# A gated stack of four attention and four feed-forward blocks: first transfers in four groups, some setup work moved behind the first norms, a new table of places and 325 unread matmuls

## The chip, the cores and the metric

One core of a Trainium2 chip. The metric is device time in microseconds of one execution: 457.86 us is the median of three runs before the change (455.61, 457.86, 459.02). "PE" is the matmul engine TensorE, "PEld" its weight loads, "DVE" is VectorE, "ACT" ScalarE, "POOL" GpSimd, and "SP" the SyncE queue that issues every DMA of this kernel.

## What is computed

Eight batches of 128 tokens with 128 features pass through eight residual steps, four of attention kind and four of feed-forward kind; each adds `tanh(gate) * block(layernorm(x))` to `x`.

```
x = x + tanh(g_xattn[0]) * L0_xattn(layernorm(x), ctx, ctx, Wi, Wf, gn)   # gated linear attention, 8 heads
x = x + tanh(g_ffn[0])   * L0_ffn(layernorm(x), Wg, W_in, W_out)          # 8 experts, top 2, capacity 320
x = x + tanh(g_xattn[1]) * L1_xattn(layernorm(x), ctx, W, b)              # linear in x plus mean of ctx
x = x + tanh(g_ffn[1])   * L1_ffn(layernorm(x), w_gate, w_up, w_down)     # 16 bit activations, global maxima
x = x + tanh(g_xattn[2]) * L2_xattn(layernorm(x), ctx, ...)               # masked, then cross attention, 16 heads
x = x + tanh(g_ffn[2])   * L2_ffn(layernorm(x), router_w, w13, w2)        # 8 experts, top 2
x = x + tanh(g_xattn[3]) * L3_xattn(layernorm(x), ctx, ctx, ...)          # cross attention, 16 heads
x = x + tanh(g_ffn[3])   * L3_ffn(layernorm(x), gate_W, W1, W2, ...)      # 8 experts of 64, top 2, and a shared one
```

In the first block each head's forget gate is `log_sigmoid(concat(x, ctx, ctx) @ Wf + bf)`, summed up along the tokens; its input gate is `concat(x, ctx, ctx) @ Wi + bi`. All eight batches' gates are needed before the decay matrices can be formed.

## The kernel before

The token dimension lies on the 128 partitions, one batch after another along the free dimension, and everything stays on the chip. The work is written as stages of items, mostly one item for each of the 8 batches: `x0_norm`, `x0_z`, `x0_t`, `x0_gate` make the normalised rows, their transpose and the gate columns; `x0_forget` (one item) makes the running sums; `x0_split` to `x0_group` are the first attention; `f0_*` the first experts; `x1_*`, `f1_*`, `a_*`, `b_*`, `f2_*`, `c_*`, `f3_*` follow. Two stages prepare things beside that: `split0` and `split2` cut expert weights into two halves of 16 bits, `ctx_kv` projects the context.

**Order.** The table `PLACE` gives each item of each stage a number, and `schedule()` sorts by it. All engines walk this one list, each doing its own part of an item; so the table is the order of work on every engine at once, and an engine that waits holds back everything behind it in the list. `Banks` hands out the eight PSUM banks in the same order.

**Unread matmuls.** `WARM` names items before which PE issues so many matmuls of 128x128 weights by 512 columns into the bank that the item is about to write. Nobody reads them. They stand ahead of the item's own waits (lines 735 to 739; line 739 is the helper `one`, which other matmuls use too). Before the change they use `identb` as weights and `maskT` as columns, and the first three stand at `x0_stack` item 0. There are 226.

**The start.** SP issues the list `loads` in order (line 580): `x`, `ctx` (tile `c`), the two gate weights (tile `wif`), four small broadcast rows and the router weight `wg0`, the first experts' `win`, seven broadcast rows, `wout`, and the rest. Each load counts up a semaphore of its group; an engine waits for a whole group. `x` and `c` form the group "x"; gate weights, `ifb`, `tg` and `wg0` form the group "x0".

- PE (line 760 on) waits for the identity and for "x", transposes `c` in two banks (line 765), waits for "x0", transposes the gate weights (line 770).
- ACT (line 1140 on) first waits for "x0" and takes `tanh` of the gates `tg` (line 1142), then makes the 16 bit identities (1144, 1145), then copies the transposes out (line 1137, a helper for all copies).
- DVE (line 1434 on) fills two stacks of 2048 words with zeros (`ast`, `mst`), small fills, then waits for "x" and makes the statistics of each batch (1360, 1362) and the normalised rows (1368).
- POOL (line 602 on) makes identities and masks, then 1/sqrt for each batch (line 598). At `x0_norm` item 4 it waits for the copied gate weights and adds their two context parts (line 730); PE's gate matmuls (800 for the context part, 802 for the `x` part) wait for that.

`x0_split` item 0 has more fills on DVE (lines 1448 to 1450), and there POOL waits for the mean of the context (`cm`, line 1540, made by DVE at `x0_gate` item 7), for the group "rows", and for `tanh`.

`split0` item 0 stands right behind `x0_forget`; there ACT waits for the groups "win" and "wout", and all further ACT work stands behind it.

## Time and profile before

| | |
|---|---|
| median of three runs | 457.86 us (455.61 to 459.02) |
| the profiled execution | 460.25 us, span 458.3 us from first to last instruction |
| busy, share of the span | PE 90%, DVE 82%, ACT 70%, POOL 49%, weight loads 58% |
| granted TensorE clock, mean | 0.975 of 2.4 GHz, as far as it is recorded |
| DMA | 11.31 MB, nearly all before 35 us and between 87 and 105 us |

The profile divides the span by instruction: start, duration, engine, line, operation, tile, and in brackets how long the engine stood idle before it and what ended that. Matmuls are pipelined, so that a busy PE need not be at its peak pace, and a matmul's duration holds its passage through the array. The granted clock is drawn from records of its changes; ahead of the first record the profile prints 1.00 for want of one, so at the start of the span a matmul's duration is the better witness.

### The profile page before, as it was taken

Reading aid. Unit: us, or ns where it says so; the run is one execution under the profiler, and the core shown is the slowest. Engines: PE = TensorE matmul, PEld = TensorE weight load, DVE = VectorE, ACT = ScalarE, POOL = GpSimd, SP = SyncE. Lnnn points to the kernel's source line nnn. Section 1 sums busy time; section 2 is a strip of 40 time slices with the busy share of each in tenths; the row PEclk is TensorE's granted clock in tenths of the full one; section 3 lists DMA queues with packets and bytes.
Section 4 is the critical chain, followed back from the end, with each engine's and each line's share of the span. In section 5 each row is a group of like instructions: output and inputs, shape, how many; then the busy total and the mean of one; then the engine's idle time right before and its main releaser. Section 6 shows DMA issues by size and latency. Waiting matters only on the chain.

```text
span 458.3 us, 11770 instructions
## 1 busy us (share of the span) xinstructions
PE 410.3 (90%) x4345; PEld 264.0 (58%) x4345; DVE 374.3 (82%) x1060; ACT 322.6 (70%) x675; POOL 223.8 (49%) x322
## 2 busy tenths in 40 slices
PE   1868998899999889937999999999989999999995
PEld 1745554556657654526656777775655666767442
DVE  7447999867979988878978998999998789898633
ACT  1369878755665347874899999887468579999360
POOL 6425779935566769112456521254675755212000
PEclk9999999999999989986999999999999999999898
DMA  5870000390000000000000000000000000000001
GB/s 178 264 69 20 1 1 2 103 249 2 1 1 1 2 0 1 1 0 0 2 3 1 4 4 3 3 2 1 3 0 2 2 2 1 4 2 3 0 1 47
DMA packets 26005, 11.31 MB, mean 25 GB/s; under 512 B 16359, under 2 KB 22877, under 8 KB 25949
## 3 DMA queue, kind: packets, MB, share of 16 engines
q1 hardware_dynamic: 25948, 10.56, 9.3%
q8 instruction: 36, 0.59, 0.5%
q14 instruction: 21, 0.16, 0.1%
...
## 4 chain that ended last, share of the span: by engine, by line
PE 49%; DVE 27%; ACT 11%; issue 6%; POOL 3%; DMA 2%; SPq 1%; DVEq 0%; ACTq 0%
PE psum L739 15%; PE psum L925 6%; PE psum L911 3%; PE psum L910 3%; PE psum L912 3%; DVE qs L1753 3%; POOL work L679 3%; DVE stats L1360 2%; PE psum L1020 2%; DVE z L1368 2%; PE psum L1006 2%; PE psum L1110 2%; DVE at L1654 2%; PE psum L1062 2%; DVE work L1642 2%
## 5 line engine op out<-in xcount | busy, mean ns | idle before, releaser
L598 POOL TENSOR_TENSOR rstd<-mv,mhalf 128x1 f32<-128x1 f32 x88 | 48.9, 559 | 111.3 <-DVE mv L1362 110.9
L679 POOL TENSOR_TENSOR work<-work 128x512 f16<-128x512 f32 x64 | 74.6, 1190 | 34.9 <-ACT work L1198 34.9
L739 PE MATMUL psum<-maskT,identb 128*128 128x512 bf16 x226 | 65.9, 389 | 2.0 <-DVE t L1564 2.0
L1753 DVE TENSOR_REDUCE qs<-psum 128x4 f16<-128x512 f32 x96 | 59.6, 688 | 3.8 <-PE psum L1020 3.4
L1248 ACT ACTIVATE work<-psum 128x512 f32<-128x512 f32 x64 | 37.2, 594 | 27.9 <-PE psum L912 26.5
L1137 ACT ACTIVATE phase<-psum 128x1024 f16<-128x1024 f16 (+2 forms) x60 | 51.0, 878 | 7.0 <-PE psum L739 5.3
L925 PE MATMUL psum<-wout,work 128*128 128x128 f16 x768 | 48.3, 220 | 4.1 <-POOL work L679 2.6
L1198 ACT ACTIVATE work<-work 128x512 f16<-128x512 f32 x64 | 38.7, 627 | 18.7 <-DVE work L1642 12.1
L925 PEld LDWEIGHTS psum<-wout,work 128*128 128x128 f16 x768 | 45.0, 98 | 9.9 <-POOL work L679 4.8
L1319 ACT ACTIVATE phase<-psum 128x512 f32<-128x512 f32 x96 | 50.2, 632 | 0.6 <-PE psum L739 0.2
L910 PE MATMUL psum<-zTh,split 128*128 128x512 f16 x128 | 49.0, 383 | 0.3 <-POOL zTl L684 0.3
L911 PE MATMUL psum<-zTl,split 128*128 128x512 f16 x128 | 49.0, 383 | 0.0
L912 PE MATMUL psum<-zTh,split 128*128 128x512 f16 x128 | 48.9, 382 | 0.0
L1642 DVE TENSOR_TENSOR work<-work,psum 128x512 f32<-128x512 f32 x64 | 41.8, 679 | 8.1 <-PE psum L912 4.7
L1654 DVE SCALAR_TENSOR_TENSOR at<-psum,gate,at 128x128 f32<-128x128 f32 x112 | 31.2, 341 | 5.7 <-PE psum L925 5.6
L739 PEld LDWEIGHTS psum<-maskT,identb 128*128 128x128 bf16 x226 | 21.5, 102 | 18.2 <-DVE t L1564 3.1
L1137 ACT ACTIVATE zT<-psum 128x128 f32<-128x128 f32 x64 | 18.0, 291 | 19.5 <-PE psum L752 19.0
L666 POOL TENSOR_TENSOR split<-stage_f,split 128x512 f16<-128x512 f32 x16 | 18.9, 1180 | 18.6 <-ACT split L1183 18.6
L1368 DVE TENSOR_SCALAR z<-x,mv,rstd 128x128 f32<-128x128 f32 x64 | 24.8, 392 | 2.6 <-POOL rstd L598 2.5
L660 POOL TENSOR_SCALAR_AFFINE_SELECT phase<-phase 128x512 f32<-128x512 f32 x32 | 19.3, 632 | 14.2 <-ACT phase L1319 14.2
L739 PE MATMUL psum<-phase,late 128*32 128x128 f32 x768 | 26.0, 276 | 0.2
L739 PEld LDWEIGHTS psum<-phase,late 128*32 128x32 f32 x768 | 19.4, 109 | 4.2 <-ACT phase L1319 1.0
(340 smaller groups left out, 937.3 us busy)
## 6 DMA issues: line engine op xcount, KB each, us to landing
...
x<-in_x SPq DMA_DIRECT2D x1, 512.0 KB, 4.2
c<-in_ctx SPq DMA_DIRECT2D x1, 512.0 KB, 5.6
...
```

Source lines behind the costliest of these rows:

```text
L598: ch.do(pool.tensor_tensor(rstd[:, col:col + 1], mv[:, col, 1:2], mhalf[:, 0:1], ALU.pow), sem("rstd_ready"))
L679: ch.do(pool.tensor_tensor(hidl[:, n % 2, k, :], act[:, n % 2, k, :], hidh[:, n % 2, k, :], ALU.subtract), sem("hid_low"))
L739: return mm_(out, a, b_, start=True, stop=True)
L910: mm_(u, winh[stage[:2]][:, e, f:f + P], xh, start=True, stop=False)
L911: mm_(u, winh[stage[:2]][:, e, f:f + P], xl, start=False, stop=False)
L912: last = mm_(u, winl[stage[:2]][:, e, f:f + P], xh, start=False, stop=True)
L925: last = mm_(u[:, j * D:(j + 1) * D], h_[:, n % 2, k, j * P:(j + 1) * P], wout16[:, w_, e, k, :], start=(k == 0 and i == 0), stop=(k == 1 ...
L1137: ch.do(A(out, view(u), ACT.Copy), banks.freed(stage, b, name))
L1319: ch.do(A(pT[:, n % 2, j, :, :], u, ACT.Exp, scale=scale), banks.freed(stage, b, f"t{j}"))
L1642: ch.do(tt(act[:, n % 2, k, :], act[:, n % 2, k, :], u, ALU.mult), free_of(stage, b, f"g{k}"))
L1654: ch.do(stt(acc[:, bb, :], ps, s, acc[:, bb, :], ALU.mult, ALU.add), fr)
L1753: ch.do(v.tensor_reduce(groups(qs[:, b, :, 3 * DA:3 * DA + 1], 4)[:, j], u, AX.X, ALU.max, negate=True), free_of(stage, b, f"s{j}"))
```

## The change

Six edits.

1. The group "x" is divided into "x" (`x` alone) and "c"; the gate weights get a group "wif" of their own; the two rows of the first norm's gain and shift get a group "gn" and are issued ahead of `win`, the other five rows stay behind it. The waits follow: DVE's first norm waits for "x" alone, PE's transposes for "c" and "wif".
2. `tanh` on ACT moves from the first instruction to `x0_gate` item 4, with its wait for "x0".
3. On DVE the fill of `mst` and of the empty parts of `q0` and `k0`, and the ones of `ast` and `mst`, move from the setup to `x0_split` item 0. ACT and POOL still wait for their signal `stack_zeros` there; ACT's part gets a wait for "c".
4. PE waits for the 16 bit identities ahead of everything, and the unread matmuls read `identb` four times over as columns in place of `maskT`.
5. `WARM` has 325 in place of 226. Counted along the order: up to and with `x0_stack` item 0, 39 (3 before); from there to `f0_t` item 0, 54 (42); to the first `f0_up`, 34 (15); to the last `f0_down`, 15 (18); to `f1_scale`, 37 (32); to `f1_down` item 0, 74 (48); behind it 72 (68).
6. `PLACE` is another table for all stages. At the start it has six norms ahead of the first `x0_z`, `x0_split` item 0 ahead of `x0_z` items 4 to 7, and item 1 ahead of `x0_z` 7. Between the two maxima `f1_gate` and `f1_prod` stand four items of `ctx_kv` in place of six, and three more before `f1_out`.

```diff
--- before.py
+++ after.py
@@ PLACE
-    "x0_norm": [1, 2, 3, 5, 7, 9, 11, 13], "x0_z": [4, 6, 8, 10, 12, 19, 24, 25],
-    "x0_t": [14, 15, 20, 21, 26, 28, 29, 32], "x0_gate": [16, 17, 22, 23, 27, 31, 33, 34],
-    "x0_split": [18, 30, 39, 45, 47, 53, 59, 66], "x0_forget": [35], "split0": [36, 72, 81, 94, 95, 103, 105, 107],
...
-    "ctx_kv": [194, 245, 246, 247, 248, 249, 250, 254], "w8": [196, 224, 232],
-    "f1_gate": [244], "scale_rows": [231], "f1_prod": [252], "f1_out": [253],
...
+    "x0_norm": [1, 2, 3, 4, 5, 6, 8, 15], "x0_z": [7, 9, 10, 14, 19, 20, 21, 27],
+    "x0_t": [11, 13, 18, 23, 26, 28, 29, 31], "x0_gate": [12, 17, 22, 25, 30, 32, 33, 34],
+    "x0_split": [16, 24, 39, 41, 45, 50, 63, 69], "x0_forget": [35], "split0": [36, 83, 89, 97, 98, 102, 103, 110],
...
+    "f1_up": [230, 231, 232, 233, 236, 237], "f1_gate": [239], "ctx_kv": [240, 241, 243, 244, 246, 249, 251, 253],
+    "f1_prod": [245], "scale_rows": [247], "f1_out": [252], "f1_down": [254, 255, 257, 259, 261, 264, 269, 275],
...
@@ WARM
-    ("x0_stack", 0): 3, ("x0_value", 0): 2, ("x0_back", 0): 1, ("x0_score", 2): 1, ("x0_back", 1): 1,
...
-    ("x1_out", 5): 3, ("x1_t", 7): 1, ("f1_t", 2): 5, ("f1_t", 3): 1, ("f1_t", 4): 4, ("f1_t", 7): 3,
-    ("f1_scale", 0): 1, ("f1_up", (0, 0)): 4, ("f1_gate", 0): 5, ("ctx_kv", 1): 6, ("ctx_kv", 4): 8,
-    ("ctx_kv", 5): 5, ("ctx_kv", 6): 7, ("f1_prod", 0): 4, ("f1_out", 0): 8, ("ctx_kv", 7): 1, ("x2_t", 0): 1,
...
+    ("setup", 0): 8, ("x0_gate", 0): 6, ("x0_t", 1): 2, ("x0_t", 2): 4, ("x0_t", 3): 2, ("x0_t", 4): 3,
+    ("x0_t", 7): 1, ("x0_forget", 0): 8, ("x0_stack", 0): 5, ("x0_score", 0): 3, ("x0_score", 1): 2,
+    ("x0_stack", 2): 1, ("x0_value", 1): 4, ("x0_back", 0): 2, ("x0_score", 2): 2, ("x0_stack", 3): 2,
+    ("x0_value", 2): 3, ("x0_stack", 4): 3, ("x0_value", 3): 3, ("x0_score", 4): 5, ("x0_back", 3): 1,
...
+    ("f1_t", 3): 7, ("f1_t", 6): 2, ("f1_t", 7): 3, ("w8", 2): 1, ("f1_up", (0, 0)): 5, ("f1_gate", 0): 1,
+    ("ctx_kv", 0): 4, ("ctx_kv", 1): 7, ("ctx_kv", 2): 8, ("ctx_kv", 3): 8, ("f1_prod", 0): 8, ("ctx_kv", 4): 6,
+    ("ctx_kv", 5): 7, ("ctx_kv", 6): 6, ("f1_out", 0): 8, ("f1_down", 0): 5, ("f1_down", 3): 1, ("a_stack", 4): 1,
...
@@ -518,16 +522,17 @@
 
         loads = [
             ("x", x[:, :, :], t["x"].rearrange("b p d -> p b d")),
-            ("x", c[:, :, :], t["ctx_1024"].rearrange("b p d -> p b d")),
-            ("x0", wif[0:H0, :], t["L0_xattn_Wi_w"]),
-            ("x0", wif[H0:2 * H0, :], t["L0_xattn_Wf_w"]),
+            ("c", c[:, :, :], t["ctx_1024"].rearrange("b p d -> p b d")),
+            ("wif", wif[0:H0, :], t["L0_xattn_Wi_w"]),
+            ("wif", wif[H0:2 * H0, :], t["L0_xattn_Wf_w"]),
             ("x0", ifb[:, 0:H0], t["L0_xattn_Wi_b"].partition_broadcast(P)),
             ("x0", ifb[:, H0:2 * H0], t["L0_xattn_Wf_b"].partition_broadcast(P)),
             ("x0", tg[:, 0:4], t["g_xattn"].partition_broadcast(P)),
             ("x0", tg[:, 4:8], t["g_ffn"].partition_broadcast(P)),
             ("x0", wg0[:, :], t["L0_ffn_Wg"]),
+        ] + [("gn", rows[:, i, :], t[n].partition_broadcast(P)) for i, n in enumerate(vecs) if n.startswith("L0_")] + [
             ("win", win, t["L0_ffn_W_in"].rearrange("e h f -> h e f")),
-        ] + [("rows", rows[:, i, :], t[n].partition_broadcast(P)) for i, n in enumerate(vecs)] + [
+        ] + [("rows", rows[:, i, :], t[n].partition_broadcast(P)) for i, n in enumerate(vecs) if not n.startswith("L0_")] + [
             ("wout", wout[:, :, :, :], t["L0_ffn_W_out"].rearrange("e (c p) h -> p e c h", p=P)),
             ("l1", w1[:, :], t["L1_xattn_W"]),
             ("l1", wq8[:, 0, :, :], t["L1_ffn_w_up"].rearrange("(c p) d -> p c d", p=P)),
@@ -633,7 +638,7 @@
                         ch.do(pool.memset(rank[:, :, e:e + 1], float(NE - e)), sem("route_consts") if e == NE - 1 else None)
                 elif stage == "x0_split":
                     if b == 0:
-                        loaded(pool, "x")
+                        loaded(pool, "c")
                         pool.wait_ge(sem("stack_zeros"), 1)
 
                     cb = c[:, b, :].rearrange("p (h d) -> p h d", h=H0)
@@ -645,7 +650,7 @@
                     ch.do(pool.tensor_tensor(v0[:, b, 0:H0 * n0].rearrange("p (h d) -> p h d", h=H0)[:, :, 0:D0], cb,
                                              bc(cm[:, b * H0:(b + 1) * H0].unsqueeze(2), [P, H0, D0]), ALU.subtract), sem("v0_ready"))
                     if b == 0:
-                        loaded(pool, "rows")
+                        loaded(pool, "gn")
                         pool.wait_ge(sem("tg_ready"), 1)
                         i = vecs.index("L0_xattn_gn_w")
                         ch.do(pool.tensor_scalar(rows[:, i:i + 2, :], rows[:, i:i + 2, :], tg[:, 0:1], None, ALU.mult))
@@ -753,18 +758,20 @@
 
             for stage, b in order:
 
+                if stage == "setup":
+                    pe.wait_ge(sem("ident_ready"), 1)
+                    pe.wait_ge(sem("ident16_ready"), 2)
                 for _ in range(WARM.get((stage, b), 0)):
                     u = banks.take(pe, stage, b, psum_units(stage, b)[0])
-                    one(u, identb[:, :], maskT[:, :, :].rearrange("p h q -> p (h q)"))
+                    one(u.rearrange("p (h q) -> p h q", h=4), identb[:, :], bc(identb[:, :].unsqueeze(1), [P, 4, P]))
                 if stage == "setup":
-                    pe.wait_ge(sem("ident_ready"), 1)
-                    loaded(pe, "x")
+                    loaded(pe, "c")
                     for i in range(2):
                         u = banks.take(pe, "setup", 0, f"ctx{i}")
                         for j in range(4):
                             last = tr(u[:, j * P:(j + 1) * P], c[:, 4 * i + j, :], ident[:, :])
                         banks.fill(last, "setup", 0, f"ctx{i}")
-                    loaded(pe, "x0")
+                    loaded(pe, "wif")
                     u = banks.take(pe, "setup", 0, "gate_w")
                     for j in range(3):
                         last = tr(u[:, j * 2 * H0:(j + 1) * 2 * H0], wif[:, j * D:(j + 1) * D], ident[0:2 * H0, 0:2 * H0])
@@ -1138,14 +1145,15 @@
 
             for stage, b in order:
                 if stage == "setup":
-                    loaded(act_, "x0")
-                    ch.do(A(tg[:, :], tg[:, :], ACT.Tanh), sem("tg_ready"))
                     act_.wait_ge(sem("ident_ready"), 1)
                     ch.do(A(ident16[:, :], ident[:, :], ACT.Copy), sem("ident16_ready"))
                     ch.do(A(identb[:, :], ident[:, :], ACT.Copy), sem("ident16_ready"))
                     for i in range(2):
                         copy_free(stage, b, f"ctx{i}", cT[:, 4 * i:4 * i + 4, :], lambda u: u.rearrange("p (b q) -> p b q", b=4))
                     copy_free(stage, b, "gate_w", wifT[:, :, :], lambda u: u[:, 0:6 * H0].rearrange("p (i g) -> p i g", i=3))
+                elif stage == "x0_gate" and b == HALF:
+                    loaded(act_, "x0")
+                    ch.do(A(tg[:, :], tg[:, :], ACT.Tanh), sem("tg_ready"))
                 elif stage == "w1":
                     u = banks.get(act_, stage, b, "bq")
                     ch.do(A(bias32[:, 7, :], u[0:2, 0:D], ACT.Copy), banks.freed(stage, b, "bq"))
@@ -1165,6 +1173,7 @@
                 elif stage == "x0_split":
 
                     if b == 0:
+                        loaded(act_, "c")
                         act_.wait_ge(sem("stack_zeros"), 1)
                     cb = c[:, b, :].rearrange("p (h d) -> p h d", h=H0)
                     kk = k0[:, b % 2, :, :]
@@ -1430,13 +1439,7 @@
             for stage, b in order:
                 if stage == "setup":
 
-                    for st_ in (ast, mst):
-                        ch.do(v.memset(st_.rearrange("p h s -> p (h s)").bitcast(F32), 0.0))
-                    ch.do(v.memset(q0[:, :, :, 3 * D0:SLOT0], 0.0))
-                    ch.do(v.memset(k0[:, :, :, 3 * D0:SLOT0], 0.0), sem("stack_zeros"))
-                    ch.sync()
-                    ch.do(v.memset(ast[:, :, 3:6], 1.0))
-                    ch.do(v.memset(mst[:, :, 0:3], 1.0))
+                    ch.do(v.memset(ast.rearrange("p h s -> p (h s)").bitcast(F32), 0.0))
                     ch.do(v.memset(magic[:, :], MAGIC))
                     ch.do(v.memset(unmagic[:, :], -MAGIC))
                     ch.do(v.memset(stats[:, :, :, 6:8], 0.0))
@@ -1445,6 +1448,13 @@
                     ch.do(v.memset(ones[:, :], 1.0), sem("ones_ready"))
                 elif stage == "x0_split":
                     if b == 0:
+
+                        ch.do(v.memset(mst.rearrange("p h s -> p (h s)").bitcast(F32), 0.0))
+                        ch.do(v.memset(q0[:, :, :, 3 * D0:SLOT0], 0.0))
+                        ch.do(v.memset(k0[:, :, :, 3 * D0:SLOT0], 0.0), sem("stack_zeros"))
+                        ch.sync()
+                        ch.do(v.memset(ast[:, :, 3:6], 1.0))
+                        ch.do(v.memset(mst[:, :, 0:3], 1.0))
                         ch.do(v.memset(qs[:, :, :, 3 * DA:4 * DA], 0.0))
                         ch.do(v.memset(ks[:, :, :, 3 * DA + 1:4 * DA], 0.0))
                         ch.do(v.memset(ks[:, :, :, 3 * DA:3 * DA + 1], 1.0), sem("stacks_filled"))
```

## Rows read from the trace of the kernel before

**Rows 1.** The page, busy time of each engine over the whole span.

```profile
PE 410.3 (90%) x4345; PEld 264.0 (58%) x4345; DVE 374.3 (82%) x1060; ACT 322.6 (70%) x675; POOL 223.8 (49%) x322
```

**Rows 2.** The chain that ended last, 0 to 60 us: start, duration, what.

```profile
4.70 7.29 DMA wg<-in_L_ffn_Wg
...
14.21 0.58 PE psum L800 x2
...
22.53 2.87 issue
...
29.95 0.40 ACT wout L1182
```

**Rows 3.** Instructions in order of time, 0 to 16 us, chosen lines.

```profile
1.29 1.76 DVE L1434 MEMSET work<- 128x2048 f32 x1 [1.29 <-PEq L1823]
...
6.90 0.29 DVE L1360 BATCH_NORM_STATS2 stats<-x 128x6 f32<-128x128 f32 x1 [0.57 <-DMA c<-in_ctx]
...
7.01 1.94 PE L765 MATMUL psum<-ident,c 128*128 128x128 f32 x8 [7.01 <-DMA c<-in_ctx]
...
7.34 0.25 DVE L1360 BATCH_NORM_STATS2 stats<-x 128x6 f32<-128x128 f32 x1
...
11.55 0.48 DVE L1448 MEMSET qs<- 128x512 uint32 x1
...
13.18 0.48 DVE L1379 CAST phase<-z 128x256 f16<-128x256 f32 x1 [0.20 <-issue]
...
14.60 0.35 DVE L1368 TENSOR_SCALAR z<-x,mv,rstd 128x128 f32<-128x128 f32 x1 [0.62 <-POOL rstd L598]
```

**Rows 4.** Stretches: bounds, length, busy time by engine, clock, DMA share, GB/s.

```profile
7.00:8.00 1.00, 0.99 (x5) 1.00 (x6) 0.92 (x5) 0.00 (x0) 0.49 (x1) 1.00 0.03 1
```

**Rows 5.** DMA issues: what, queue, size, us from issue to landing.

```profile
x<-in_x SPq DMA_DIRECT2D x1, 512.0 KB, 4.2
...
wout<-in_L_ffn_W_out SPq DMA_DIRECT2D x1, 0.5 KB, 11.1
```

**Rows 6.** PE's matmuls by shape, 0 to 32.2 us and 33 to 90 us.

```profile
L739 PE MATMUL psum<-maskT,identb 128*128 128x512 bf16 x3 | 1.5, 626 | 0.0
...
L739 PE MATMUL psum<-maskT,identb 128*128 128x512 bf16 x72 | 20.1, 380 | 2.0 <-DVE t L1564 2.0
```

**Rows 7.** Instructions in order of time, 12 to 30 us, chosen lines.

```profile
12.76 0.86 SPq L580 DMA_DIRECT2D wout<-in_L_ffn_W_out  x1
...
16.53 1.21 DVE L1540 TENSOR_REDUCE cm<-c 128x64 f32<-128x1024 f32 x1
...
22.57 0.23 DVE L1498 TENSOR_TENSOR gi<-psum,ifb 128x64 f32<-128x64 f32 x1 [4.60 <-PE psum L802]
...
23.21 0.26 ACT L1201 ACTIVATE ga<-ga 128x64 f32<-128x64 f32 x1 [1.89 <-DVE ga L1503]
...
23.49 1.28 ACT L1203 ACT_TABLE_LOAD   x1
...
28.05 1.46 PE L739 MATMUL psum<-maskT,identb 128*128 128x512 bf16 x3
```

**Rows 8.** Stretches of 10 us, columns as in rows 4.

```profile
70.00:80.00 10.00, 8.68 (x47) 4.46 (x45) 9.26 (x22) 9.44 (x26) 9.64 (x14) 1.00 0.01 2
...
90.00:100.00 10.00, 10.00 (x70) 5.71 (x68) 7.64 (x19) 4.11 (x8) 4.13 (x5) 0.83 1.09 320
```

**Rows 9.** Instructions in order of time, 183 to 216 us, chosen lines.

```profile
193.72 1.67 PE L739 MATMUL psum<-maskT,identb 128*128 128x512 bf16 x7
...
196.53 3.01 ACT L1137 ACTIVATE stage_f<-psum 128x512 f32<-128x512 f32 x6
...
199.91 3.43 ACT L1269 ACTIVATE work<-phase,q_inv 128x512 int16<-128x512 f32 x4
...
208.89 0.80 PE L739 MATMUL psum<-ident,mx 128*128 128x128 f32 x2 [9.71 <-DVE mx L1722]
...
209.47 0.63 PE L739 MATMUL psum<-maskT,identb 128*128 128x512 bf16 x1
```

More of the change, by code:

```diff
@@ new lines @@
+    "a_exp": [291, 298, 305, 316, 325, 336, 350, 361], "a_av": [297, 304, 315, 324, 335, 352, 363, 367],
+    "b_kv": [300, 308, 319, 328, 339, 356, 369, 381], "a_back": [301, 310, 323, 337, 344, 358, 374, 385],
+    "a_wt": [307, 317, 329, 340, 349, 371, 378, 388], "a_wo": [313, 326, 334, 348, 355, 376, 387, 393],
+    "a_norm": [314, 332, 346, 353, 360, 382, 391, 398], "b_qt": [322, 341, 354, 362, 375, 389, 397, 412],
+    "b_q": [330, 345, 359, 366, 380, 395, 401, 420], "b_stack": [343, 357, 365, 373, 399, 404, 408, 429],
@@ new lines @@
+    "b_max": [351, 364, 368, 379, 403, 409, 418, 433], "b_again": [370, 372, 394, 405, 415, 419, 438, 450],
+    "b_exp": [377, 384, 402, 417, 423, 432, 443, 460], "b_av": [383, 390, 410, 421, 434, 435, 453, 468],
+    "b_back": [386, 400, 414, 426, 445, 448, 463, 478], "b_wt": [392, 407, 422, 436, 449, 458, 471, 482],
+    "b_wo": [396, 411, 428, 441, 452, 461, 477, 486], "b_norm": [406, 424, 437, 446, 457, 464, 488, 493],
+    "b_ft": [413, 427, 440, 451, 465, 476, 490, 497], "b_f": [416, 431, 442, 456, 472, 485, 495, 504],
[7 rows of a table added]
@@ new lines @@
+    "c_stack": [544, 552, 569, 576, 591, 604, 612, 617], "c_max": [550, 560, 575, 580, 601, 610, 616, 621],
+    "c_again": [556, 566, 581, 590, 609, 615, 622, 634], "c_exp": [564, 571, 585, 599, 614, 619, 628, 640],
+    "c_av": [574, 578, 595, 607, 620, 623, 635, 645], "c_back": [586, 588, 602, 613, 627, 631, 641, 648],
+    "c_wt": [589, 596, 608, 625, 633, 644, 650, 654], "c_wo": [593, 606, 618, 629, 638, 647, 653, 657],
+    "f3_z": [600, 624, 630, 637, 642, 649, 659, 661], "f3_t": [626, 632, 636, 639, 652, 656, 660, 662],
@@ L134 @@
+    "f3_route": [643, 663], "f3_up": [646, 664], "f3_gt": [651, 665], "f3_gate": [655, 667], "f3_down": [658, 668],
+    "f3_back": [666, 669],
 }
```

37 lines of the change are left out of this document (11 added, 26 removed), and 55 rows, old and new, of tables (PLACE, WARM).

## The prediction

> **What bounds the kernel.** I read the busy times first, then the chain of waits from the start, the instructions of the first 30 us in order of time, the DMA traffic under them, matmul durations by shape, and last the places where the new unread matmuls fall. PE is busy 410.3 of 458.3 us [rows 1], so 48 us are all the idle time in which 99 further unread matmuls can hide. In 70 to 80 us four engines share the bound (PE 8.68, DVE 9.26, ACT 9.44, POOL 9.64 of 10 [rows 8]): a microsecond saved ahead of that is kept only if all four start earlier, and extra work inside it is not free.
>
> The start is the one place with a long single cause. The chain leaves SP at 4.70 us and waits 7.29 us for the router weight, the last of group "x0" [rows 2]. PE had transposed `c` from 7.01 on [rows 3], but ACT, whose first instruction is `tanh`, could copy nothing out before 12.0, and the gate weights sit in the same group. Yet in 7 to 8 us the queues moved 1 GB/s [rows 4]: `x`, `c` and the gate weights, issued first, must have been in by then. After that PE alone carries the chain through the gates of the eight batches, from 14.21 to 22.53 us [rows 2].
>
> Why are the gates slow? A 512-column matmul takes 626 ns ahead of 32 us and 380 ns after 33 [rows 6]. The three unread ones at 28.05 take 1.46 us, so (1.46 - 0.63) / 2 = 0.42 us for each further one, against (1.67 - 0.38) / 6 = 0.215 for the seven at 193.72 [rows 6, 7, 9]. So PE was at the lower of its two levels, 1.2 GHz, for the whole start, though it looks busy, and at 2.4 GHz behind the dense columns that begin at 28 us.
>
> **The start, step by step**, in the new order with durations of the old trace.
>
> *DVE.* `x` lands 4.2 us after its issue (0.79, the start of the queue's list), at 5.0 [rows 5]; the fill left ahead of it, 1.76 us from 1.29 [rows 3], and small ones end well before. So the first norm starts at 5.0 instead of 6.90. A norm costs 7.34 - 6.90 = 0.44, a `z` 0.35 [rows 3]: eight norms and four `z` end at 5.0 + 3.5 + 1.4 = 9.9. Now come the moved fills, which had lain under the transfers: 1.76 for `mst` and, an estimate from the fill of 0.48 [rows 3] by size, 0.8 for four small ones: 2.5, with `stack_zeros` at about 12. The old fills take 13.18 - 11.55 = 1.6, the first split 0.8 [rows 3], to 14.8. `z` 4 to 6, split 1 and `z` 7: 1.05 + 0.6 + 0.35, to 16.8. The context mean, 1.21 + 0.2 [rows 7], to 18.2. Then DVE can take the gates; before, it stood waiting for PE until 22.57 [rows 7].
>
> *PE and ACT.* The eight unread matmuls of the setup take at most 8 x 0.42 = 3.4 us and end before `c` if the identities are there by 3.5; POOL and ACT make these first. `c` comes at 6.9 and its transposes take 1.94 at most [rows 3]. From the old landing at 12.0 to the first gate 2.2 us passed [rows 2], with copies, weight transposes and POOL's addition in them; half of the copies now lie beside the transposes, so the gates may start near 10.5. The six unread ones ahead of them take 1.3 us at 2.4 GHz, about as long as that wait. Eight batches took 8.3 us at 1.2 GHz [rows 2], half of it at 2.4; the twelve unread ones among them add 2.6. PE would need 6.8 us, to 17.3, but for batch 4 it waits for `z` 4 (15.2), for batch 7 for `z` 7 (16.8), and ends near 18. Gates on DVE at **18.3**, 4.3 us earlier.
>
> *What is queued behind the new waits.* On ACT the copies for batches 2 and 3 stand behind `stack_zeros` at 12; PE reaches them no earlier. POOL waits at the same place, but as before its next work needs the context mean, at 18. `tanh` waits for "x0" at about 16.5; that landed at 12.0 [rows 2]: nothing. Behind it are the copy for batch 7 and the exponential of the gates. POOL's scaling of the gain rows needs `tanh` and "gn", both earlier than the mean. SP issues two more rows ahead of `win`, which ACT needs only behind `x0_forget`.
>
> A table load could come with the moved `tanh`, as ACT's first function is now a copy. The exponential at 23.21 needed none after `tanh` and copies, the logarithm 1.28 us [rows 7]: between 0 and 1.28; I take 0, the row of the same functions. The Trainium skill ("ScalarE: Activation LUTs", What ACT_TABLE_LOAD costs) puts a switch at about 2.66 us, drain included, so by it a load would make the sum 1.4 us worse than by the row. No row here shows such a drain.
>
> *Behind the gates.* `x0_forget` runs as before, 7.4 us from 22.57 to 29.95 [rows 2, 7], its small matmuls at the higher level (-0.4, an estimate: five small matmuls, each under 0.1 shorter). Its eight unread ones, 1.7 us, lie in the 2.87 us in which PE waits for the logarithm [rows 2]. Start: -4.3 - 0.4 = **-4.7 us**. Then ACT needs `wout`, at 25.3; it landed at 12.76 + 11.1 = 23.9 [rows 5, 7], 1.4 us of slack. With two rows now ahead of `win` it may come later; bounds -4.7 and 0.
>
> **f1.** Ahead of `f1_prod` ACT copies six items of `ctx_kv` (3.01 us from 196.53) and starts its next scaling only at 199.91 [rows 9]. Four items are 1.0 us less, one weight split of 0.4 more [rows 2] comes in front: -0.6. PE then waits 9.71 us, up to 208.89, and the unread matmul at 209.47 takes 0.63, the lower level [rows 9]. The new order puts three items and 27 unread matmuls there, some 3 us (an estimate, twice ACT's 0.5 for each copy) and 27 x 0.215 = 5.8, so PE should stay at 2.4 GHz; only the first matmul group behind gains, about 0.6, then DVE sets the pace. Ahead of `f1_prod` two items go and five unread ones come, 1.1 us: about even, no delay. Together **-1.2**, from -1.6 to +1.
>
> **The other unread matmuls, the new places.** Between `x0_stack` 0 and the first `f0_up` are 31 more, 6.7 us of PE; its idle time in 70 to 80 is 1.3 us [rows 8]. Between 0 and +6.7; I take **+0.8**, nearer the idle end, as the other three engines are fuller there. The stretch 90 to 100 has a clock of 0.83 with PE busy throughout [rows 8]: 1.7 us lost there, behind a wait for the routing that stays; 0, from -1.7 to +1.7. For the rest of the table no row shows a term: 0, from -3 to +3. `identb` streams as many columns as `maskT`: 0, and no row shows a gain or loss by data.
>
> **Sum.** -4.7 - 1.2 + 0.8 = -5.1 on the profiled 460.25 us (span 458.3 and 1.95 around it): 455.1. That execution stands 2.4 above the median of 457.86; from the median, 452.7.
>
> **Rivals.**
> - *Slower: the clock stays low over the gates.* For it: PE looked busy from 14 to 22 us and stayed at 1.2 GHz. The unread ones then cost 0.42 each: gates from 10.5 + 6 x 0.42 = 13.0 take 8.3 + 12 x 0.42 = 13.3, to 26.3, 3.8 us later than before; eight ahead of the sums take 3.4 in place of 2.87 idle. About +4.3, less 1.2 of f1, plus 2 where the other 31 also meet a lower level: 463. Against: dense columns from 3 to 9 us, and dense columns at 28 did raise it. It decides if unread matmuls beyond 10 us still go at 0.42. Chance 0.09.
> - *The clock rises, and falls again while PE waits for `z` 4.* The trace has such a fall behind the wait before 208.89 [rows 9]. Batches 4 to 7 then take 4 x 1.04 + 4 x 0.42 = 5.8 us from 15.2, to 21.0; start -1.9, sum -2.3: 455.5. Chance 0.10. The Trainium skill ("TensorE: Matmul & The Clock Gate", HAM oscillation) has this rule, that waits between bursts bring the throttle back; row 208.89 agrees for a wait of 10 us, and none shows one of 2.
> - *The start is saved and spent again*: the full engines of 70 to 80 us, or the 31 matmuls on PE's chain, or worse places, give back 2 to 5 us. 454.7 to 457.7. Chance 0.22.
> - *`wout` is the floor*: landing behind 25.3, each microsecond costs one; at 28, 455.4. Chance 0.05.
> - *The forecast*, 447 to 454: chance 0.54.
>
> **Numbers.** One per cent, 4.6 us, is what can be told from no change. Below 453.3 us: 0.47, the most of the forecast. Above 462.4: 0.11, the first rival and mishaps of the table. Within: 0.42, the rest. The range 446 to 459.5 takes in a saved clock drop and the good end of the table (-1.7 - 3 - 2) and, above, all rivals but the first.
>
> **What would show it.** Right: first norm near 5.0, unread matmuls of 380 ns before 10 us, `gi` near 18.3, ACT's first `wout` split near 25 without a DMA ahead, full clock at 209. Wrong: 626 ns among the gates; `gi` behind PE; a DMA as releaser at `split0`; idle PE at 40 to 90 us gone, but `f0_up` no earlier.

## The result: 0.6% slower, the start saved and more than spent again

| kernel | median | ratio to before, 95% interval |
|---|---|---|
| before, 20 runs on the same chip | 457.70 us (455.21 to 460.59) | 1 |
| after, 20 runs | 460.73 us (456.7 to 465.58) | 1.0061 [1.0041, 1.0080] |

The forecast was 452.7 us, and the time lies 1.2 above the top of its range. The third rival came true, "the start is saved and spent again", at a higher price than it was given. The profiled execution of after took 461.02 us with a span of 458.9, close to its median. The ratio leaves out the three slowest runs of after (464.7 to 465.6 us), which have the lowest granted clock.

**The start came as forecast.** Instructions of after in order of time, 3 to 26 us, chosen lines (columns as in [rows 3]):

```profile
3.29 3.57 PE L744 MATMUL psum<-identb 128*128 128x512 bf16 x8 [3.29 <-ACT identb L1150]
...
4.97 0.29 DVE L1369 BATCH_NORM_STATS2 stats<-x 128x6 f32<-128x128 f32 x1 [1.71 <-DMA x<-in_x]
...
8.79 1.46 PE L744 MATMUL psum<-identb 128*128 128x512 bf16 x6
...
16.26 0.21 ACT L1156 ACTIVATE tg<-tg 128x8 f32<-128x8 f32 x1
...
18.12 0.22 DVE L1508 TENSOR_TENSOR gi<-psum,ifb 128x64 f32<-128x64 f32 x1 [0.31 <-PE psum L809]
...
25.64 0.42 ACT L1191 ACTIVATE wout<-wout 128x256 f16<-128x256 f32 x1 [0.29 <-DMA wout<-in_L_ffn_W_out]
```

The first norm starts at 4.97 (6.90 in [rows 3]), the six unread matmuls at 8.79 run at the higher level, `tanh` at 16.26 brings no table load, the gates reach DVE at 18.12 (22.57 in [rows 7]; forecast 18.3), and ACT's first `wout` split starts at 25.64 (29.95 in [rows 2]; forecast 25.3). There `wout` itself is the last to come, by 0.29 us.

**At the first expert matmuls nothing is left.** PE of after, 71 to 77 us:

```profile
71.57 0.60 PE L744 MATMUL psum<-identb 128*128 128x512 bf16 x2
73.43 0.33 PE L757 MATMUL psum<-ident,z 128*128 128x128 f32 x1 [1.26 <-DVE z L1377]
75.07 0.33 PE L757 MATMUL psum<-ident,z 128*128 128x128 f32 x1 [1.31 <-DVE z L1377]
75.24 0.59 PE L744 MATMUL psum<-identb 128*128 128x512 bf16 x2
75.67 0.38 PE L917 MATMUL psum<-zTh,split 128*128 128x512 f16 x1
...
76.39 0.63 PE L917 MATMUL psum<-zTh,split 128*128 128x512 f16 x1
```

L757 is the transpose of the rows `z` (`f0_t`), L917 the first `f0_up`. It starts at 75.67, and at 75.43 before. PE waits twice for `z` of items 6 and 7, and the matmuls from 76.2 to 79.7 run at the lower level (0.63 for 0.38). Busy time of the engines of after, 70 to 80 us (columns as in [rows 4]):

```profile
70.00:80.00 10.00, 7.43 (x29) 3.02 (x28) 8.26 (x11) 9.39 (x24) 10.00 (x14) 0.83 0.00 0
```

Against [rows 8], PE fell from 8.68 to 7.43, and POOL rose from 9.64 to a full 10.00. So PE is the waiter here: it waits for DVE's `z`, and DVE for POOL's `rstd`. POOL of after, 65 to 75 us:

```profile
65.30 0.43 POOL L689 TENSOR_TENSOR zTl<-zT,zTh 128x128 f16<-128x128 f32 x1
65.69 1.16 POOL L671 TENSOR_TENSOR split<-stage_f,split 128x512 f16<-128x512 f32 x1
66.80 0.67 POOL L674 TENSOR_TENSOR wout<-wout 128x256 f16<-128x256 f32 x1
67.43 0.56 POOL L603 TENSOR_TENSOR rstd<-mv,mhalf 128x1 f32<-128x1 f32 x1
67.97 1.68 POOL L730 TENSOR_TENSOR hr<-hv,mhalf 128x8 f32<-128x8 f32 x1
69.62 0.44 POOL L689 TENSOR_TENSOR zTl<-zT,zTh 128x128 f16<-128x128 f32 x1
70.02 1.30 POOL L671 TENSOR_TENSOR split<-stage_f,split 128x512 f16<-128x512 f32 x1
71.28 0.72 POOL L674 TENSOR_TENSOR wout<-wout 128x256 f16<-128x256 f32 x1
71.97 0.42 POOL L689 TENSOR_TENSOR zTl<-zT,zTh 128x128 f16<-128x128 f32 x1
72.35 0.55 POOL L603 TENSOR_TENSOR rstd<-mv,mhalf 128x1 f32<-128x1 f32 x1
72.87 0.42 POOL L689 TENSOR_TENSOR zTl<-zT,zTh 128x128 f16<-128x128 f32 x1
73.26 0.56 POOL L603 TENSOR_TENSOR rstd<-mv,mhalf 128x1 f32<-128x1 f32 x1
```

Two items of `split0` (L671 and L674) stand ahead of the last two `rstd`, for which `z` 6 and 7 wait. `f0_up` (0,0) needs the first four `z` alone, whose last low half (`zTl`) is there at 73.3; the new table puts it behind `f0_t` 6 and 7, and so it waits until 75.67. All of PE is 93% busy (90% in [rows 1]), and 99 further unread matmuls are in that:

```profile
PE 425.0 (93%) x4444; PEld 269.7 (59%) x4444; DVE 374.9 (82%) x1060; ACT 321.7 (70%) x675; POOL 224.4 (49%) x322
```

### The profile page after: what moved, and what is told of

Read it like the earlier page. It is cut to its first block, busy times and chain, and to the rows that moved or that the text cites. A ratio compares the mean times of both kernels' runs of the same rounds, so it can differ in the third digit from the quotient of the medians.

```text
span 458.9 us, 11970 instructions
## 1 busy us (share of the span) xinstructions
PE 425.0 (93%) x4444; PEld 269.7 (59%) x4444; DVE 374.9 (82%) x1060; ACT 321.7 (70%) x675; POOL 224.4 (49%) x322
## 4 chain that ended last, share of the span: by engine, by line
PE 37%; DVE 20%; ACT 6%; issue 4%; POOL 2%; DVEq 0%; ACTq 0%
PE psum L744 15%; DVE qs L1763 5%; PE psum L932 2%; DVE at L1664 2%; PE psum L1027 2%; PE psum L917 2%; PE psum L919 2%; PE psum L918 2%; PE psum L1069 2%; DVE stats L1369 2%; PE psum L1117 2%; POOL work L684 2%; PE psum L1023 2%; PE psum L751 1%; PE psum L1013 1%
## 5 line engine op out<-in xcount | busy, mean ns | idle before, releaser
L744 PE MATMUL psum<-identb 128*128 128x512 bf16 x325 | 93.0, 391 | 4.6 <-ACT identb L1150 3.3
L917 PE MATMUL psum<-zTh,split 128*128 128x512 f16 x128 | 49.6, 387 | 0.5 <-DVE work L1652 0.5
L744 PEld LDWEIGHTS psum<-identb 128*128 128x128 bf16 x325 | 31.4, 103 | 30.7 <-issue 6.2
L919 PE MATMUL psum<-zTh,split 128*128 128x512 f16 x128 | 49.4, 386 | 0.0
L1377 DVE TENSOR_SCALAR z<-x,mv,rstd 128x128 f32<-128x128 f32 x64 | 23.4, 374 | 3.6 <-POOL rstd L603 3.4
L665 POOL TENSOR_SCALAR_AFFINE_SELECT phase<-phase 128x512 f32<-128x512 f32 x32 | 19.3, 631 | 11.1 <-ACT phase L1328 11.0
L919 PEld LDWEIGHTS psum<-zTh,split 128*128 128x128 f16 x128 | 12.7, 100 | 15.7 <-issue 1.1
```

The lines of the kernel that those rows point to most:

```text
L744: return mm_(out, a, b_, start=True, stop=True)
L917: mm_(u, winh[stage[:2]][:, e, f:f + P], xh, start=True, stop=False)
L919: last = mm_(u, winl[stage[:2]][:, e, f:f + P], xh, start=False, stop=True)
```

## The experiments

"Last `x`" is the start of DVE's addition for item 7, the end of the first attention; it, "`f0_up`" and "`f0_down`" (the first of each) are starts in us in the profiled execution. Each comes from one execution, and a stretch in which the clock fell is longer, so these columns are read by several kernels at once. "New" is the changed kernel's, "old" that of before. "Early" is the order up to and with `f0_t` 7, "late" all behind it. All but the first row have the edits of the start. The theories by their letters: A, the place of `f0_up` behind `f0_t` 6 and 7; B, full engines (POOL) as a floor in 70 to 80 us; C, the unread matmuls on PE's chain; D, the later places; E, POOL's splits ahead of the last norms; F, E and seven unread matmuls hiding one another.

| kernel | order early, late | unread | ratio [95%] | last `x` | `f0_up` | `f0_down` |
|---|---|---|---|---|---|---|
| before | old, old | 226 | 1 | 73.49 | 75.43 | 89.44 |
| after | new, new | 325 | 1.0061 [1.0041, 1.0080] | 70.34 | 75.67 | 89.64 |
| e1_start | old, old | 226 | 0.9950 [0.9925, 0.9976] | 69.66 | 71.60 | 85.60 |
| e2_start_warm | old, old | 262 | 0.9925 [0.9899, 0.9951] | 68.55 | 70.49 | 84.48 |
| e8_new_warm | old, old | 325 | 1.0089 [1.0065, 1.0113] | 69.30 | 71.25 | 85.42 |
| e3_old_warm | new, new | 226 | 1.0062 [1.0041, 1.0083] | 70.99 | 76.41 | 89.51 |
| e4_up_ahead | new, new | 325 | 1.0034 [1.0009, 1.0059] | 70.52 | 73.54 | 87.98 |
| e9_up_split | new, new | 325 | 1.0019 [0.9997, 1.0041] | 70.16 | 73.17 | 87.61 |
| e13_two_splits | new, new | 325 | 1.0030 [0.9999, 1.0061] | 70.78 | 72.46 | 86.94 |
| e16_after_less | new, new | 318 | 1.0056 [1.0034, 1.0078] | 70.83 | 75.04 | 87.60 |
| e5_late_old | new, old | 289 | 1.0009 [0.9988, 1.0030] | 70.03 | 75.15 | 87.55 |
| e7_both | new, old | 289 | 0.9977 [0.9945, 1.0010] | 70.35 | 73.36 | 87.86 |
| e12_both_split | new, old | 289 | 0.9985 [0.9966, 1.0005] | 70.93 | 73.94 | 88.43 |
| e14_both_two | new, old | 289 | 0.9960 [0.9938, 0.9981] | 70.62 | 72.08 | 86.87 |
| e15_less_seven | new, old | 282 | 0.9976 [0.9960, 0.9993] | 70.78 | 71.61 | 86.30 |
| e17_split_behind | new, old | 289 | 0.9993 [0.9974, 1.0013] | 70.24 | 72.29 | 88.77 |
| e18_both_less | new, old | 282 | 0.9972 [0.9947, 0.9997] | 69.25 | 70.85 | 87.49 |
| e6_late_new | old, new | 297 | 0.9936 [0.9913, 0.9959] | 68.44 | 70.39 | 84.75 |
| e10_f1_new | old, f1 new | 285 | 0.9899 [0.9876, 0.9921] | 69.08 | 71.02 | 85.03 |
| e11_tail_new | old, f1 and tail new | 280 | 0.9919 [0.9887, 0.9951] | 68.67 | 70.60 | 84.59 |

### The start by itself

```diff
 # the changed kernel, with the table of before; e1: and its WARM
-PLACE, WARM = new
+PLACE, WARM = old
 # e2: e1, and of the new WARM the entries up to and with x0_stack 0
+("setup", 0): 8, ("x0_gate", 0): 6, ... ("x0_forget", 0): 8, ("x0_stack", 0): 5
```

> The changed kernel's start edits alone (transfer groups, moved fills, moved tanh), with the old table of places and the old 226 unread matmuls. Theory A (the saved start was lost because in the new table the first f0_up stands behind f0_t 7, whose 1/sqrt waits on POOL behind weight splits): PE begins the gates at about 10.3 at 1.2 GHz and the gates reach DVE near 19, 3.5 us earlier than before; the old order keeps that, first f0_up near 72.5, ratio to the kernel before 0.993. Rival B (POOL's weight splits are a floor for the first f0_down, whatever the start): gates near 19, but f0_down still near 89, ratio 1.000. Rival C (the 99 further unread matmuls fill PE and cost the time): as A here, 0.993. Rival D (the new places of the later blocks lose the time by themselves): as A here.

> As the start edits alone, with the old places, plus the 39 unread matmuls up to x0_stack 0 of the new kernel (262 in all). A: gates near 18, 4.4 us earlier than before, first f0_up near 71.5, ratio 0.991. B: f0_down still near 89, ratio 1.000. C: 36 unread ones more, in idle time: between A and 0.995. D: as A.

Both beat the kernel before. The start with its unread matmuls is worth 0.75%, 3.4 us [2.2, 4.6]. In e2 `f0_up` starts 4.94 us earlier than before, so 70 to 80 us lets the whole saving through with the old order: the full engines there are no floor (rival B). The other theories had forecast the same for these two kernels.

### Which part spends it

```diff
 # e3: the changed kernel with the old WARM      # e8: e1 with the new WARM
 # e5: new order and WARM up to f0_t 7, old behind
 # e6: e2 up to f0_t 7, new order and WARM behind
 # e4: the changed kernel with one number changed
-    "f0_up": [107, 111, ...
+    "f0_up": [104.5, 111, ...
 # e7: e5 with f0_up (0, 0) ahead of f0_t 6
```

> The changed kernel with its own table and start edits, but with the old 226 unread matmuls. Theory C (the 99 further unread matmuls eat the saving, on PE's chain between the first attention and the first expert matmuls): the first f0_down starts at least 2 us before the 89.64 of the changed kernel, and the ratio falls to 1.000 or below. Theory A + D (the table does): f0_down within 1 us of 89.6 or later, since the old list lacks the unread matmuls that raise the clock at the gates (gi near 18.8 as in e1) and has its others before items that now stand elsewhere; ratio 1.004 to 1.012.

> The changed kernel with one number of its table altered: the first f0_up stands ahead of f0_t 6 and 7 (104.5 for 107), as in the old table. A: first f0_up near 73.3 in place of 75.7, no fall of the clock at 76, first f0_down near 87, 2 to 3 us less than the changed kernel: ratio to the kernel before 1.000. B: f0_up earlier, f0_down unchanged at 89.6, ratio 1.006. C and D: ratio 1.006, as the unread matmuls and the later places are the same.

> The changed kernel's order and unread matmuls up to and with f0_t 7, then the old order and the old unread matmuls of everything behind. A: f0_up and f0_down as in the changed kernel (75.7 and 89.6), so behind them as the kernel before: ratio 1.000 to 1.002. D: the later places are what costs, so 1.4 to 2.8 us less than the changed kernel: ratio 1.000 to 1.003, with the later stages as in the kernel before; if the ratio stays at 1.006, D is wrong. C: 1.003, as only part of the further matmuls is left (289).

> The best so far (start edits, old table, 262 unread matmuls: ratio 0.9925) up to f0_t item 7, and behind it the changed kernel's order and unread matmuls, 297 in all. Theory D (the later places cost): f0_down near 84.5 as there, the down item 9 to second half of f0 x near 30 us in place of 27.1, shorter again in x1 by 2, f2 1.3 us longer, end 1.5 to 3.5 later; ratio 0.996 to 1.000. Rival (the later places cost nothing, all is lost ahead of f0_down): ratio 0.991 to 0.994.

> The changed kernel's early half with f0_up (0,0) moved ahead of f0_t items 6 and 7, and the old table and unread matmuls behind f0_t 7 (289 in all). Theory A + D together: e5_late_old had the second alone (ratio 1.0009, f0_down 87.6); the first takes about 2 us off the first f0_up and 1.5 off f0_down, so f0_down near 86 and ratio 0.996 to 0.998, still above the 0.9925 of the old early order, because 53 items ahead of f0_up still stand in other places. Rival (f0_up's place is hidden by POOL and the routing): ratio 1.000 to 1.002.

*The list of unread matmuls belongs to its order.* e3 is as slow as after, so the number of unread matmuls is not what makes after slow. (Its gates reach DVE at 19.55, 1.4 us later than in after, so up to that much of their cost may be hidden in it.) Yet 63 more of them, on the old order, cost e8 1.6% against e2:

> Start edits and the old table, as in the best so far, but with all 325 unread matmuls of the new list, each ahead of the item that the list names. Theory C (63 more of them cost PE on its chain): first attention some 0.7 us longer (as the changed kernel's against the same table with the old list), f0_down 1 us or more behind the 84.5 of the kernel with 262, ratio 0.995 to 0.999. Rival (they lie in idle time): f0_down within 0.5 us of 84.5, ratio 0.991 to 0.994.

Neither side of that came: `f0_down` is 0.9 later as theory C has it, but most of the loss is behind. From the second half of `f0`'s addition to the first `f1` row 64.6 us pass in e8, 59.4 in e2. The list names items; where an item stands elsewhere in the order, its unread matmuls stand in no wait. That is a reading of the rows. Busy time in 187 to 197 us (columns as in [rows 4]), e8:

```profile
187.00:197.00 10.00, 10.00 (x50) 5.95 (x48) 5.21 (x7) 8.96 (x13) 0.32 (x1) 1.00 0.01 2
```

and e2:

```profile
187.00:197.00 10.00, 4.87 (x25) 2.55 (x22) 6.82 (x14) 9.23 (x14) 1.15 (x1) 0.90 0.00 0
```

PE is full in e8 where it was half idle, and its next global maximum, that of `f1_out`, comes at 206.7, 5.1 after that of e2; at the maximum before it, 192.19 against 189.25, it was 2.9 behind. e3 and e8 mix list and order, so neither prices the matched pair of after.

*The late order* costs 0.5% behind the new early part (e5 against after 0.0052, e7 against e4 0.0057): 2.4 to 2.6 us. Behind the old early part e6 against e2 is 0.0011, within the intervals and on the side of e6's rival, though the profiled end lies 2.4 us later. In every kernel with the late order new, the stretch from the tenth group of `f0_down` to the second half of `f0`'s addition is longer (30.16 in after, 30.17 in e6; 27.14 before, 27.13 in e2), and some 2 us of that come back in `x1`. POOL there, e6:

```profile
133.09 4.63 POOL L829 TENSOR_TENSOR work<-work 128x512 f16<-128x512 f32 x4
137.68 1.16 POOL L816 TENSOR_TENSOR split<-stage_f,split 128x512 f16<-128x512 f32 x1
141.07 2.28 POOL L829 TENSOR_TENSOR work<-work 128x512 f16<-128x512 f32 x2 [2.23 <-ACT work L1352]
143.31 1.16 POOL L816 TENSOR_TENSOR split<-stage_f,split 128x512 f16<-128x512 f32 x1
146.61 2.58 POOL L829 TENSOR_TENSOR work<-work 128x512 f16<-128x512 f32 x2 [2.15 <-ACT work L1352]
```

and e2:

```profile
137.10 2.59 POOL L816 TENSOR_TENSOR work<-work 128x512 f16<-128x512 f32 x2 [1.75 <-ACT work L1339]
141.76 2.58 POOL L816 TENSOR_TENSOR work<-work 128x512 f16<-128x512 f32 x2 [2.08 <-ACT work L1339]
144.31 0.54 POOL L735 TENSOR_TENSOR rstd<-mv,mhalf 128x1 f32<-128x1 f32 x1
145.06 0.58 POOL L735 TENSOR_TENSOR rstd<-mv,mhalf 128x1 f32<-128x1 f32 x1 [0.21 <-DVE mv L1503]
145.60 1.15 POOL L803 TENSOR_TENSOR split<-stage_f,split 128x512 f16<-128x512 f32 x1
```

The new order puts two items of `split2` between the last products of `f0_cut` (`work`), the old one only behind them. That is read, not shown: no run moved them alone. It is also not all of it. From the first matmul of `f1_down` to the first half of `f2`'s addition, a stretch in which the clock falls in none of these kernels, the new late order takes 144.7 to 144.8 us (e4, e6, e13, e16) and the old one 142.9 to 143.1 (e1, e2, e5): 1.8 us more, which no run took apart.

*The place of `f0_up`* moves its own start by 1.8 to 2.1 us and the time by 0.3% in both pairs (e4 against after 0.0027, between theory A and the others; e7 against e5 0.0032), but each pair's intervals overlap. At the first `f0_down` nothing of the gain is left: it starts at 87.55 in e5 and at 87.86 in e7. It comes 17.5 us behind the last `x` in e4, e5, e7, e9 and e12, wherever `f0_up` stands, and 15.9 us behind it in before, e1, e2, e10 and e11. PE's first `f0_down` stands behind the counting matmuls of the routing, which wait for DVE (1.50 us in e7, at 85.66), and from `z` 7 on DVE is busy without a gap up to there, in e5 and e7 alike. So `f0_up` was not on the chain there, and theory A is not shown: the 0.3% may be the place's or may come from falls of the clock further on.

The 89.64 of after holds a fall of the clock besides. e5, with the same order and list up to `f0_t` 7, waits as long for `z` 6 and 7 and stays at the higher level:

```profile
73.13 0.33 PE L895 MATMUL psum<-ident,z 128*128 128x128 f32 x1 [1.25 <-DVE z L1515]
74.77 0.33 PE L895 MATMUL psum<-ident,z 128*128 128x128 f32 x1 [1.31 <-DVE z L1515]
```

Its `f0_down` starts 2.1 us before that of after; its expectation had 89.6, as in after.

### Why `f0_up` is still late: three covers over one another

With its place mended `f0_up` waits for POOL's `zTl` 3 (at 73.54 in e4, 70.49 in e2).

```diff
 # e9 (on e4), e12 (on e7): split0 item 1 ahead of the last three x0_group items
-    "split0": [36, 83, 89, ...
+    "split0": [36, 72.5, 89, ...
 # e13 (on e4), e14 (on e7): items 1 and 2
+    "split0": [36, 72.5, 80.5, ...
 # e15 (on e14), e16 (on after), e18 (on e17):
-("x0_back", 7): 7
 # e17: e14 with split0 item 2 behind f0_z 7
```

> The changed kernel with two numbers of its table changed: f0_up (0,0) ahead of f0_t 6, and split0 item 1 back ahead of the last three x0_group items (72.5 in place of 83). Theory E (POOL's split0 item 1 stands ahead of rstd 6, zTl 3 and rstd 7 and delays them): split0 item 1 runs before 64 us on POOL, zTl 3 near 71.9 in place of 73.1, first f0_up near 72.4 (73.5 with the first of the two edits alone), f0_down near 87, ratio 0.999 to 1.002. Rival (the first attention itself is later, POOL is not what f0_up waits for): f0_up at 73.3 or later, ratio 1.002 to 1.006.

> The changed kernel's early half with both moves (f0_up (0,0) ahead of f0_t 6, split0 item 1 ahead of the last x0_group items), the old table and list behind f0_t 7. Theory A + D + E: f0_up near 72.3 (73.36 without the second move), f0_down near 86.8, ratio 0.994 to 0.997; what then still parts it from the 0.9925 of the old early order is the longer first attention (44.8 against 43.4 us from the first split0 copy to the last x). Rival (POOL's hold is hidden): f0_up 73.3, ratio 0.9965 to 0.999.

Item 2 simply took item 1's slot on POOL (1.30 and 0.72 us from 69.85 in e9), and `f0_up` gained 0.4 or nothing. So both were moved:

> The changed kernel with f0_up (0,0) ahead of f0_t 6 and split0 items 1 and 2 both ahead of the first f0_t (72.5 and 80.5). With item 1 moved alone, item 2 stood in the same place on POOL (1.30 + 0.72 us from 69.85, ahead of zTl 2, rstd 6 and zTl 3), and f0_up came at 73.17. Theory E (a split on POOL between the last x and zTl 3 is what holds f0_up): zTl 3 by 71.3, f0_up by 71.8, f0_down by 86.6, ratio 0.997 to 1.000. Rival (POOL only takes up time that f0_up would wait for z anyway): f0_up at 72.9 or later, ratio 1.001 to 1.004.

> The same two moves and f0_up's, with the old table and list behind f0_t 7 (289 unread). Theory A + D + E: f0_up by 71.9, f0_down by 86.4, ratio 0.993 to 0.996, so that the longer first attention (1.4 us) is nearly all that parts it from the 0.9925 of the old early order. Rival: as e12, 0.9985.

`zTl` 3 came 1.5 earlier, at 71.57, as theory E has it, but `f0_up` only 1.1, at 72.46, and the ratio of e13 fell among the rival's. PE of e13:

```profile
64.53 1.68 PE L744 MATMUL psum<-identb 128*128 128x512 bf16 x7 [0.49 <-DVE t L1574]
66.05 0.38 PE L877 MATMUL psum<-ident,phase 128*128 128x128 f32 x2
...
72.02 0.60 PE L744 MATMUL psum<-identb 128*128 128x512 bf16 x2
72.46 0.38 PE L917 MATMUL psum<-zTh,split 128*128 128x512 f16 x1
```

PE now has no gap in these 8 us, and 29 of its matmuls are unread. At `f0_down` the two moves show more: in e13 and e14 it comes 16.2 us behind the last `x`, not 17.5. The seven at 64.53 hold the transposes at 66.05, for whose copy DVE waits 0.98 us, here and in after. Taking them away:

> e14 without the seven unread matmuls ahead of x0_back 7 (282 left). In e14 PE begins them at 64.36, where its bank comes free, they take 1.5 us, the transposes L1015 start at 65.89, and DVE waits 0.98 for the copy behind them before nrm at 66.61. Theory C' (these seven stand on the chain of the last norm): that wait goes, the last x 0.8 to 1.2 earlier (69.6), f0_up 0.6 to 1.2 earlier (near 71.2), f0_down near 86.1, ratio 0.993 to 0.995. Rival (PE is needed at 66 anyway, or its clock falls without them): x less than 0.4 earlier, ratio 0.996 or more.

> The changed kernel without the same seven (318 left), nothing else. Theory C': wait of 0.98 at 66.33 before nrm gone, last x near 69.4, first f0_up near 74.7 in place of 75.67 (rstd 7 on POOL follows the last x), ratio 1.003 to 1.006. Rival: f0_up within 0.4 of 75.67, since POOL's two splits stand between x and rstd 6, ratio 1.006.

DVE's wait went in both, and the last `x` came no earlier (70.78 against 70.62; 70.83 against 70.34). POOL of e15 shows why: `split0` stands ahead of `hr` 7, which the last `x` needs.

```profile
65.53 1.15 POOL L808 TENSOR_TENSOR split<-stage_f,split 128x512 f16<-128x512 f32 x1
66.64 0.66 POOL L811 TENSOR_TENSOR wout<-wout 128x256 f16<-128x256 f32 x1
67.27 0.42 POOL L826 TENSOR_TENSOR zTl<-zT,zTh 128x128 f16<-128x128 f32 x1
67.66 0.55 POOL L740 TENSOR_TENSOR rstd<-mv,mhalf 128x1 f32<-128x1 f32 x1
68.18 1.64 POOL L867 TENSOR_TENSOR hr<-hv,mhalf 128x8 f32<-128x8 f32 x1
```

> e14 with split0 item 2 behind f0_z 7 in place of ahead of f0_t 0 (POOL then has one split, not two, before zTl 3, as the kernel before has it). In e15 POOL ran without a gap from 65.5 to 72, with the split ahead of hr, so that the last x came no earlier though PE and DVE were ready. Theory F (POOL's second split is the floor there, PE's seven unread matmuls stand just under it): with PE still late, the last x 0 to 0.5 earlier than e14's 70.62, zTl 3 near 70.9, f0_up bound by PE near 72.0; ratio 0.995 to 0.998. Rival (a longer first attention from elsewhere): all as e14 within 0.2.

> e17 without the seven unread matmuls ahead of x0_back 7 as well (282). Theory F: POOL and PE were each the cover of the other, and only both together move it: last x near 69.3, zTl 3 near 70.3, f0_up near 70.8, f0_down near 85.5, ratio 0.992 to 0.995. Rival: last x 70.5 as in e14, e15 and e17, ratio 0.996 to 0.998.

Theory F holds for `f0_up`: one cover off gives 0.5 at best (e15 71.61, e17 72.29; e14 72.08), both give 1.2 (70.85; the last `x` 69.25), to 0.4 of e2. It fails for the time: e17 came at 0.9993 and e18 at 0.9972, both above their forecasts. The split that was moved away stands in the way further on, as the rows read: in e18 PE waits 1.55 us at 75.81 and 0.72 at 78.37 for ACT's copies, the clock falls from 77.6 to 84.4, and `f0_down` starts at 87.49, 3.0 after e2's. e14, e15, e17 and e18 differ in time by little more than their intervals.

### A version that beats both

```diff
 # e10: e2 with the new order and WARM from f1_scale to f1_down 0
 # e11: e10 with the new order and WARM behind the last f2_down
```

> The best so far (0.9925) with the changed kernel's order and unread matmuls in the stretch from f1_scale to f1_down alone (four ctx_kv items between the maxima, 285 unread in all). The prediction's f1 term, measured as -0.8 between xq and the first f1_down: end 0.4 to 1.2 us earlier, ratio 0.990 to 0.9915, clock full near 203. Rival (DVE sets the pace there, the clock buys nothing): 0.992 to 0.994.

> The kernel with the new f1 stretch (0.9899) and, behind the last f2_down, the changed kernel's order and unread matmuls, 280 in all. The profiled changed kernel took 20.5 us from the last c_wo to the end against 21.9 before, but 0.5 to 1.2 more ahead of it, where its clock had fallen. Theory (the tail is the same, the clock fall only sits elsewhere): ratio 0.988 to 0.992. Rival (the new tail is better by itself): 0.985 to 0.988.

e10 is the fastest by its median ratio (0.9899), as its theory had it, but its interval meets those of e2 and e11. The gain shows in the profiles of the new stretch that have no fall of the clock in it. From the first quantised row of `f1` to the first row of `f1_down` 42.82 us pass in e1 and e2, with the old stretch, and 41.65 in e4 and e11, with the new one. e11:

```profile
163.81 0.49 DVE L1821 TENSOR_SCALAR c<-zT,q_inv 128x512 f32<-128x512 f32 x1
201.01 0.49 PE L878 MATMUL psum<-ident,mx 128*128 128x128 f32 x2 [2.42 <-DVE mx L1866]
205.46 0.35 DVE L1878 SCALAR_TENSOR_TENSOR x<-psum,q_last,x 128x128 f32<-128x128 f32 x1
```

and e2:

```profile
163.71 0.49 DVE L1819 TENSOR_SCALAR c<-zT,q_inv 128x512 f32<-128x512 f32 x1
201.77 0.80 PE L876 MATMUL psum<-ident,mx 128*128 128x128 f32 x2 [9.90 <-DVE mx L1864]
206.53 0.35 DVE L1876 SCALAR_TENSOR_TENSOR x<-psum,q_last,x 128x128 f32<-128x128 f32 x1
```

PE waits 2.42 us instead of 9.90 for the maximum of `f1_out` and is at the higher level there. e10 has the order and list of e11 up to here, but in its profiled execution the lower level stands from 162.6 to 166.1 and from 203.6 to 207.0, and it takes 42.97 us. In the time the gain is not told apart: e2, e10 and e11 are to be taken as one, 0.8 to 1.0% faster than before. The tail shows no gain of its own in the time (e11, as its theory had it).

## Why the prediction was wrong, point by point

- **Bound and start: right.** Gates 18.12 (18.3), `wout` 25.64 (25.3), no table load. The mechanism was told too large in one point: in e1 the gates run at the lower level (0.58 for a pair at 10.13, 0.59 at 18.15; 0.29 at 10.08 in after) with no unread matmul ahead of them, and still reach DVE at 18.78. In the five kernels with the same order and the unread ones they do so at 17.69 to 18.19. So the unread matmuls and their clock are worth 0.6 to 1.1 us; the rest of the 4.5 us came with the other edits of the start, which no run parts from one another. By the median the start gives 3.4 us of the forecast 4.7; the profiled run of before stood 2.4 above its median, so the two agree no better than that.
- **`wout` as the floor: just reached.** Landing 13.8 us after its issue (11.1 in [rows 5]), it ends the wait at 25.64 by 0.29 us. The rival's mechanism was there, its price nearly nothing.
- **f1, -1.2: right, where no fall of the clock met it.** Full level and a shorter wait came, in after too:

```profile
208.75 0.49 PE L744 MATMUL psum<-ident,mx 128*128 128x128 f32 x2 [2.42 <-DVE mx L1732]
```

  against 9.71 us and 0.80 in [rows 9]. From the first quantised row to the first row of `f1_down` e4 and e11 take 1.17 us less than e1 and e2. In after the clock fell at 209.4, right behind that maximum, and 0.6 of it is left (42.22 us). The shares are near the forecast's: 0.2 us up to the maximum of `f1_prod` (forecast 0), 0.7 from there to that of `f1_out`, where ACT's copies stand (0.6), and 0.3 behind it (0.6).
- **The other unread matmuls, +0.8, and "for the rest of the table no row shows a term: 0": the step that failed.** Together with f1 these stood at -0.4. Measured, after against e2, they are 0.0136, 6.2 us: some 2.5 by the late order (as the pairs on the new early part have it) and the rest, 3.8, by the early one (e5 against e2, 0.0084). At the first `f0_down` e5 is 3.1 us behind e2: 1.5 of that is the longer first attention (the last `x` at 70.03, not 68.55), and 1.6 stands between the last `x` and `f0_down`. Of these 1.6 the two splits on POOL are 1.3 (17.5 to 16.2 us in e13 and e14). The longer first attention has POOL's splits and seven unread matmuls ahead of the last norm in it: with the second split and the seven out of the way the last `x` comes at 69.25 (e18). Of the 31 unread matmuls behind the +0.8 only these seven were taken away alone, for 0.6 us at `f0_down` (e15 against e14). None of these parts has a price in time of its own: the intervals overlap, and in e17 and e18 the clock fell ahead of `f0_down`. Which place in the early order costs how much time stays open.
- **Why it failed.** The diff showed the place of `split0` 1 and 2 among the last norms and of `split2` among the last `f0_cut`; each could be set beside POOL's 9.64 of 10 in [rows 8]. A row for POOL there was read for its share of busy time alone, not for what it does in which order. With three engines full, zero is no neutral guess for a reordering: there is more to lose than to gain.
- **The rivals on the clock** did not come over the gates. In after a fall came at `f0_up`, behind two waits of 1.26 and 1.31 us. The Trainium skill ("TensorE: Matmul & The Clock Gate", HAM oscillation) has waits between bursts bring the throttle back. The rows here do not settle whether these two did: e5 waits 1.25 and 1.31 us at the same place, e16 2.01 and 1.31, and neither falls.
